# Softmax-weight times value products of a 16-head mixing layer: on VectorE alone instead of divided between VectorE and GpSimd

## The chip, the cores and the metric

The kernel runs on one core of a Trainium2 chip. The metric is the device time in microseconds of one execution, the median over several runs. The engines are TensorE (PE, matmuls into the accumulation memory PSUM), VectorE (DVE), ScalarE (ACT), GpSimd (POOL) and SyncE (SP, which issues the DMAs).

## The reference

Two layers follow each other on x of shape (2, 512, 128), float32. Layer 0 is a modulated linear layer, a layer norm, attention with 8 heads over 512 positions, and a residual. Layer 1 is what the change touches: a modulated linear layer gives every token a key vector of 128 values, which is read as 16 heads of 8; the 16 heads of one token attend to each other; a second modulated linear layer and a mixture of 8 experts (the two best of each token, hidden width 512, gelu) follow, and a residual. The head mixing is, cut from the reference:

```python
kx = modulated_linear(x, s, k_aff_w, k_aff_b, k_w, k_b)
kx = kx.reshape(B, N, H, D)            # H = 16 heads, D = 8
q = k = v = kx
scores = jnp.einsum('bnhd,bnjd->bnhj', q, k) / math.sqrt(D)
A = jax.nn.softmax(scores, axis=-1)
out = jnp.einsum('bnhj,bnjd->bnhd', A, v).reshape(B, N, F)
out = modulated_linear(out, s, o_aff_w, o_aff_b, o_w, o_b)
```

## The kernel before

The 1024 tokens are cut into U = 4 units of 256 tokens, each of TU = 2 tiles of 128 tokens, one token to a partition. No planner orders the work: each engine has its own instruction list, written out by hand, and semaphores tie the lists together.

The head mixing of a unit goes through these steps, all with tokens on partitions. `take_keys` (L1035) copies the keys from PSUM, added to their bias, twice in a row into `K2`, so that a window that starts at head r shows the heads rotated by r. `key_sums` multiplies every head with the heads at rotations 0 to 8 (`key_products`, L222, 1152 products a token): tile 0 on VectorE, tile 1 on GpSimd, which starts as soon as `K2_ok` is set; VectorE sums both (L1045). `mix_scores` lays out the 16x16 scores, and takes and subtracts their maximum (L1052 to L1061). ScalarE takes the Exp (`mix_exp`, L807) and sets `sexp_ok`. `mix_sums` (L1065, L1066) gives the denominators. `mix_values` multiplies the weights with the rotated values, 16 heads x 8 values x 16 rotations = 2048 products a token and tile (`value_products`, L229, into `prod2`), and sums over the rotations (L1075). `mix_normalise` (L1079) multiplies with the reciprocals and sets `mix_ok`. The two factors of L229 are read with steps of 16 and 8 elements, the result is written in one run.

The tile 0 of `prod2` is its own buffer (the trace names it prod), the tile 1 lies in what `qres` held (qres in the trace). In tile 0 VectorE multiplies all 16 heads. In tile 1 it multiplies the first SHARE = 4 heads and GpSimd the other 12 (`second_value_products`), which wait for `sexp_ok`, for the sums of the unit before and for `prod_ok`; VectorE waits for `vprod_ok` ahead of the sum of tile 1.

After the mixing TensorE transposes the result (`mix_back`, L540), ScalarE copies it (L817), TensorE multiplies with `wo1` (`mix_out`, L546), ScalarE writes x2 (L821), and gate, split of x2 into a high and a low part, and the experts of that unit follow. An expert is `up` (L578 to L580, 6 matmuls for each half), gelu on ScalarE (L857), `down` (L598, 8 matmuls for each tile) and an add on VectorE (`add_expert`, L1129) into `acc`. The down products of the first four experts alternate between two PSUM banks, and `free_output` makes `down` of expert e wait for the add of expert e - 2.

The units are staggered. In the pass over unit u the experts of u run beside the head mixing of unit c = u + 1 and the attention of unit v = u + 2. The mixing of unit 0 stands ahead of the passes. In the passes over units 0 and 1, VectorE's list around the mixing is: adds of experts 1 and 2, `mix_sums`, product and sum of tile 0, add of expert 3, product and sum of tile 1, `mix_normalise`. GpSimd adds experts 4 to 7 there (L352) from what ScalarE has scaled, and splits x2. In the pass over unit 2 (mixing of unit 3) there is no attention, and VectorE's list is: `mix_sums`, product and sum of tile 0, adds of experts 0 and 1, product and sum of tile 1, `mix_normalise`, adds of experts 2 and 3. TensorE's list there is: down 1, up 5, down 2, up 6, down 3, up 7, `mix_back`, down 4, `mix_out`, down 5, `gate_scores` and so on.

For unit 0 TensorE's list has between its attention products and the experts: `mix_back`, `mix_out`, the reciprocals of unit 1, and then the score product of unit 2 (L464), which waits for the reload of `qst` and `kst` by 12 DMAs of the second batch.

Of the kernel before, what the change touches and what calls it, by code (L numbers as in the profile page):

```python
# [18 lines left out]
ALU = mybir.AluOpType  # L19
# [8 lines left out]
H1, DH1 = 16, 8  # L28
# [13 lines left out]
TU = 2  # L42
# [24 lines left out]
def build(nc, a, out):  # L67
    with ExitStack() as ctx:
        def sb(name, shape, dt=F32):
            return ctx.enter_context(nc.sbuf_tensor(name, shape, dt))  # L70

        def sem(name):
            return ctx.enter_context(nc.semaphore(name))
# [41 lines left out]
        prod2 = sb("prod2", [P, D, H1])  # L115
# [51 lines left out]
        def take(flat, at, width):  # L167
            return flat[:, at:at + width], at + width
# [15 lines left out]
        sexp, at = take(early_flat, at, TU * H1 * H1)  # L184
        s16, ssub, sexp = (t.rearrange("p (t r h) -> p t r h", t=TU, r=H1) for t in (s16, ssub, sexp))
        w_scratch = prod2[:, :, :].rearrange("p d r -> p (d r)")
        prod2 = [prod2[:, :, :], res_flat[:, 0:D * H1].rearrange("p (d r) -> p d r", d=D)]
# [5 lines left out]
                 "smax_ps smax_red nparts_ok nm_t nmT_ok nm_ld0 nm_ld1 nm_ld2 nm_ld3 nm_ld4 sT_ps exp_ok pv_ps oraw_ok den_ps rec_ok "  # L193
                 "rbc_ok rb_ps onorm_ok ao_ps x1_ok k1_ps K2_ok ssub_ok sexp_ok mixr_ok mix_ok mix_t mixT_ok x2_ps x2_ok g_ps glog_ok "
                 "gsub_ok gexp_ok comb_ok comb_t combT_ok init_ps init_ok h_ps gelu_ok y2_ps acc_ok "
                 "out_st0 out_st1 out_st2 out_st3 dve_chain prod_ok vprod_ok ld_w1 w1_ok x2_split w1_scaled w1_rest w1_high demk_ps sdemk_ok x2_scaled x2_rest x2_high scaled_ok").split()
        s = {n: sem(n) for n in names}

        block = ctx.enter_context(nc.Block())
# [2 lines left out]
        def cols(b, tile=None):  # L202
            return slice(b * T, (b + 1) * T) if tile is None else slice(b * T + tile * P, b * T + (tile + 1) * P)
# [9 lines left out]
        def window(tile, dims, head=0):  # L213

            full = K2[:, tile, :, :]
            return bass.AP(tensor=full.tensor, offset=full.offset + head * DH1, ap=[list(full.ap[0])] + dims)

        SHARE = H1 // 4

        def key_products(engine, tile):  # L220

            return engine.tensor_tensor(prod[:, tile, :, :], K2[:, tile, 0, :].unsqueeze(1).to_broadcast([P, NR, D]),  # L222
                                        window(tile, [[DH1, NR], [1, D]]), ALU.mult)

        def value_products(engine, tile, first=0, end=H1):

            w, n = sexp[:, tile, :, :], end - first
            weights = bass.AP(tensor=w.tensor, offset=w.offset + first, ap=[list(w.ap[0]), [1, n], [0, DH1], [H1, H1]])
            return engine.tensor_tensor(prod2[tile].rearrange("p (h d) r -> p h d r", h=H1)[:, first:end, :, :], weights,  # L229
                                        window(tile, [[DH1, n], [1, DH1], [DH1, H1]], first), ALU.mult)  # L230

        def adds_on_pool(u):

            return u + 2 < U

        def splits_on_pool(u):

            return 0 < u < U - 1
# [73 lines left out]
        @block.gpsimd  # L312
        def _(pool):
            pool.memset(ones[:, :], 1.0).then_inc(s["const_ok"], 1)
            pool.memset(eps_col[:, 0:1], 1e-8).then_inc(s["const_ok"], 1)
            pool.memset(eps_col[:, 1:2], 1e-5).then_inc(s["const_ok"], 1)

            pool.wait_ge(s["ld_early"], 16)
            w = early_in[:, 0:3 * D].rearrange("p (j d) -> p j d", j=3)
            pool.tensor_tensor(sqw, w, w, ALU.mult).then_inc(s["sqw_ok"], 1)  # L320

            pool.memset(vaug[:, :, :, :], 0.0).then_inc(s["vaug_zero"], 1)
            pool.wait_ge(s["vaug_zero"], 1)
            pool.memset(vaug[:, :, :, DH0:DH0 + 1], 1.0).then_inc(s["vaug_ok"], 1)

            for b in range(B):
                pool.wait_ge(s[f"ld_x{b}"], 16)
                pool.wait_ge(s["y_ok"], b + 1)
                pool.tensor_tensor(xy[:, cols(b)], xT[:, cols(b)], y[:, cols(b)], ALU.add).then_inc(s["xy_ok"], 1)
            pool.wait_ge(s["xy_ok"], B)  # L330
            pool.memset(kst[STACK:STACK + 3, :, :], 1.0).then_inc(s["kones"], 1)

            pool.wait_ge(s["ld_w1"], 16)
            pool.wait_ge(s["kones"], 1)
            for c in range(0, E, 2):
                part = w1[:, c:c + 2, :].rearrange("p e f -> p (e f)")
                high, low = (t[:, c:c + 2, :].rearrange("p e f -> p (e f)") for t in (w1h, w1l))
                scaled, rest = (w_scratch[:, i * 2 * F:(i + 1) * 2 * F] for i in range(2))
                pool.tensor_scalar(scaled, part, SPLIT, None, ALU.mult).then_inc(s["w1_scaled"], 1)
                pool.wait_ge(s["w1_scaled"], c // 2 + 1)  # L340
                pool.tensor_tensor(rest, scaled, part, ALU.subtract).then_inc(s["w1_rest"], 1)
                pool.wait_ge(s["w1_rest"], c // 2 + 1)
                pool.tensor_tensor(high, scaled, rest, ALU.subtract).then_inc(s["w1_high"], 1)
                pool.wait_ge(s["w1_high"], c // 2 + 1)
                pool.tensor_tensor(low, part, high.bitcast(F32), ALU.subtract).then_inc(s["w1_ok"], 1)
                pool.wait_ge(s["w1_ok"], c // 2 + 1)
            def add_scaled(u, e):

                k = u * E + e
                pool.wait_ge(s["scaled_ok"], u * (E - RING) + e - RING + 1)  # L350
                pool.wait_ge(s["acc_ok"], k * TU)
                pool.tensor_tensor(acc[:, u % 2, (e + 1) % 2, :, :], acc[:, u % 2, e % 2, :, :], scaled_out[:, e % 2, :, :], ALU.add).then_inc(s["acc_ok"], TU)  # L352
                pool.wait_ge(s["acc_ok"], (k + 1) * TU)


            def second_key_products(c):
                pool.wait_ge(s["K2_ok"], c + 1)
                key_products(pool, TU - 1).then_inc(s["prod_ok"], 1)

            def second_value_products(c):  # L360
                pool.wait_ge(s["sexp_ok"], c + 1)
                if c:
                    pool.wait_ge(s["mixr_ok"], c * TU)
                pool.wait_ge(s["prod_ok"], c + 1)
                value_products(pool, TU - 1, SHARE, H1).then_inc(s["vprod_ok"], 1)
                pool.wait_ge(s["vprod_ok"], c + 1)

            def split_x2(c):

                n = c - 1  # L370
                pool.wait_ge(s["x2_ok"], c + 1)
                pool.wait_ge(s["h_ps"], c * E * 2)
                pool.tensor_scalar(x2s, x2T, SPLIT, None, ALU.mult).then_inc(s["x2_scaled"], 1)
                pool.wait_ge(s["x2_scaled"], n + 1)
                pool.tensor_tensor(x2u, x2s, x2T, ALU.subtract).then_inc(s["x2_rest"], 1)
                pool.wait_ge(s["x2_rest"], n + 1)
                pool.tensor_tensor(x2h[:, :], x2s, x2u, ALU.subtract).then_inc(s["x2_high"], 1)
                pool.wait_ge(s["x2_high"], n + 1)
                pool.tensor_tensor(x2l[:, :], x2T, x2h[:, :].bitcast(F32), ALU.subtract).then_inc(s["x2_split"], 1)
                pool.wait_ge(s["x2_split"], c + 1)  # L380

            second_key_products(0)
            for c in range(U):
                second_value_products(c)
                u = c - 1
                if u >= 0 and adds_on_pool(u):
                    add_scaled(u, RING)
                if splits_on_pool(c):
                    split_x2(c)
                if u >= 0 and adds_on_pool(u):  # L390
                    add_scaled(u, RING + 1)
                    add_scaled(u, RING + 2)
                if c + 1 < U:
                    second_key_products(c + 1)
                if u >= 0 and adds_on_pool(u):
                    add_scaled(u, RING + 3)
# [529 lines left out]
        def _(dve):  # L926
            v_ = nc.vector
            chain = [0]

            def link(ins):  # L930

                chain[0] += 1
                ins.then_inc(s["dve_chain"], 1)
                dve.wait_ge(s["dve_chain"], chain[0])
# [132 lines left out]

            def mix_values(u, t):

                if t < TU - 1:  # L1070
                    link(value_products(v_, t))
                else:
                    link(value_products(v_, t, 0, SHARE))
                    dve.wait_ge(s["vprod_ok"], u + 1)
                v_.tensor_reduce(mixr[:, t, :], prod2[t], AX.X, ALU.add).then_inc(s["mixr_ok"], 1)  # L1075

            def mix_normalise(u):
# [94 lines left out]
            for u in range(U):  # L1172
                c, v = stages(u)
# [98 lines left out]
```

## Time and profile before

| | |
|---|---|
| median of 3 runs | 312.83 us (311.84 to 316.27) |
| span of the profiled execution | 310.8 us |
| time of the profiled execution beside its span | the profile gives the span alone; it lies 2.0 us under the median |
| busy share PE / DVE / ACT / POOL | 77% / 69% / 43% / 31% |
| chain that ended last, by engine | PE 47%, DVE 37%, ACT 6%, issue 5%, POOL 2% |
| mean granted TensorE clock | 0.819 of full speed |

Times in the profile are microseconds from the first instruction unless marked ns. In its groups, "out<-in" names what is written and what is read, with partitions x elements and the number type, and "idle before <-" is the time in which the engine stood still ahead of the instruction, with what ended it. Ends of matmuls are modelled, and durations on POOL are rough.

### The profile page before, as it was taken

How to read it: one execution, taken by the hardware profiler on the slowest of the kernel's cores; microseconds unless marked ns; L12 is line 12 of the kernel's file. 1: busy time of each engine (PE TensorE's matmuls, PEld its weight loads, DVE VectorE, ACT ScalarE, POOL GpSimd, SP SyncE). 2: the span in 40 equal slices, each digit the busy share in tenths (PEclk: the TensorE clock that was granted, in tenths of full speed). 3: DMA queues.
4: the chain of work that ended last, by engine and by line, in shares of the span. 5: the costliest groups of instructions: out<-in, count | busy, mean ns of one | idle time of the engine just before them, and what ended most of it. 6: DMA issues, size and time to landing. Idle time of an engine off the chain costs nothing.

```text
span 310.8 us, 4188 instructions
## 1 busy us (share of the span) xinstructions
PE 238.5 (77%) x1609; PEld 184.7 (59%) x1609; DVE 212.9 (69%) x343; ACT 134.1 (43%) x283; POOL 97.3 (31%) x53
## 2 busy tenths in 40 slices
PE   4939028599877639997857989879399962999996
PEld 3526023234432326786637967756398862998995
DVE  3456997888668969777992497969617799462122
ACT  1311000347256013548652645777156770357540
POOL 4599999500044300300700460042006570000000
PEclk9965555557975865799995999999669997799999
DMA  6604910000070960000000000000000000000000
GB/s 213 269 0 71 114 17 2 2 0 0 2 271 17 124 64 0 0 2 2 3 0 0 2 0 19 3 0 2 0 0 3 18 2 0 0 2 18 2 0 17
DMA packets 5745, 9.82 MB, mean 32 GB/s; under 512 B 790, under 2 KB 4958, under 8 KB 5470
## 3 DMA queue, kind: packets, MB, share of 16 engines
q1 hardware_dynamic: 5726, 9.56, 14.9%
q8 instruction: 12, 0.20, 0.3%
q14 instruction: 7, 0.06, 0.1%
HBM read 5.84 MB, written 0.52 MB: 20 GB/s over the span
## 4 chain that ended last, share of the span: by engine, by line
PE 47%; DVE 37%; ACT 6%; issue 5%; POOL 2%; DMA 1%; DVEq 0%; ACTq 0%; POOLq 0%
PE PB L598 14%; DVE prod L229 11%; PE PB L464 6%; PE PB L578 4%; DVE nmax L1000 4%; PE PB L580 3%; PE PB L579 3%; DVE pT L970 3%; PE PB L445 3%; POOL early L222 2%; DVE mixr L1075 2%; PE PB L482 2%; DVE ssum L1065 1%; DVE parts L963 1%; ACT pT L793 1%
## 5 line engine op out<-in xcount | busy, mean ns | idle before, releaser
L598 PE MATMUL PB<-w,hT 128*128 128x128 f32 x512 | 66.4, 285 | 5.8 <-DVE xT L1129 5.8
L857 ACT ACTIVATE hT<-PB,early_in 128x256 f32<-128x256 f32 x128 | 51.4, 474 | 44.6 <-PE PB L580 44.4
L598 PEld LDWEIGHTS PB<-w,hT 128*128 128x128 f32 x512 | 63.6, 201 | 6.6 <-issue 6.0
L1000 DVE TENSOR_REDUCE nmax<-PB 128x1 f32<-128x512 f32 x64 | 40.6, 684 | 10.2 <-PE PB L464 10.0
L578 PE MATMUL PB<-x2h,w1h 128*128 128x256 f32 x128 | 43.9, 343 | 3.1 <-ACT hT L857 2.8
L793 ACT ACTIVATE pT<-PB 128x512 f32<-128x512 f32 x64 | 35.1, 595 | 11.1 <-PE PB L482 10.8
L579 PE MATMUL PB<-x2l,w1h 128*128 128x256 f32 x128 | 38.3, 299 | 0.0
L580 PE MATMUL PB<-x2h,w1l 128*128 128x256 f32 x128 | 38.3, 299 | 0.0
L229 POOL TENSOR_TENSOR qres<-early 128x1536 f32<-128x1536 f32 x4 | 23.7, 5924 | 45.9 <-ACT early L807 45.9
L1129 DVE SCALAR_TENSOR_TENSOR xT<-PB,comb,xT 128x128 f32<-128x128 f32 x48 | 14.6, 345 | 31.2 <-PE PB L598 31.0
L464 PE MATMUL PB<-kst,qst 96*128 96x512 bf16 x64 | 27.4, 493 | 10.3 <-ACT early L770 7.1
L229 DVE TENSOR_TENSOR prod<-early 128x2048 f32<-128x2048 f32 x4 | 34.0, 8510 | 0.1
L482 PE MATMUL PB<-qst,kst 99*128 99x256 bf16 x128 | 26.4, 322 | 8.4 <-ACT pT L793 8.1
L578 PEld LDWEIGHTS PB<-x2h,w1h 128*128 128x128 f32 x128 | 26.9, 210 | 7.7 <-ACT hT L857 4.8
L222 POOL TENSOR_TENSOR early<-early 128x1152 f32<-128x1152 f32 x4 | 12.5, 3135 | 60.0 <-DVE early L1035 60.0
L579 PEld LDWEIGHTS PB<-x2l,w1h 128*128 128x128 f32 x128 | 26.9, 211 | 0.4
L580 PEld LDWEIGHTS PB<-x2h,w1l 128*128 128x128 f32 x128 | 26.7, 209 | 0.0
L482 PEld LDWEIGHTS PB<-qst,kst 99*128 99x128 bf16 x128 | 10.7, 106 | 21.6 <-ACT pT L793 19.0
L352 POOL TENSOR_TENSOR xT<-xT,parts 128x256 f32<-128x256 f32 x8 | 5.8, 728 | 41.8 <-ACT parts L847 41.2
L464 PEld LDWEIGHTS PB<-kst,qst 96*128 96x128 bf16 x64 | 6.2, 106 | 20.0 <-DVE nmax L1000 9.5
L492 PE MATMUL PB<-pT,vaug 128*32 128x256 f32 x256 | 17.4, 418 | 0.5 <-ACT early L813 0.5
L540 PE MATMUL PB<-late_in,early 128*128 128x128 f32 x8 | 2.4, 404 | 17.6 <-DVE early L1079 17.6
(145 smaller groups left out, 352.2 us busy)
## 6 DMA issues: line engine op xcount, KB each, us to landing
hT<-in_w SPq DMA_DIRECT2D x1, 2048.0 KB, 10.2
w<-in_w SPq DMA_DIRECT2D x1, 2048.0 KB
qst<-parts SPq DMA_DIRECT2D x12, 128.0 KB, 5.1
kst<-parts SPq DMA_DIRECT2D x12, 128.0 KB, 5.9
late_in<-in_late SPq DMA_DIRECT2D x1, 718.0 KB, 6.2
xT<-in_xT SPq DMA_DIRECT2D x2, 256.0 KB, 4.0
out<-xT SPq DMA_DIRECT2D x4, 128.0 KB, 1.8
early_in<-in_early SPq DMA_DIRECT2D x1, 278.5 KB, 3.0
```

Source lines behind the costliest of these rows:

```text
L222: return engine.tensor_tensor(prod[:, tile, :, :], K2[:, tile, 0, :].unsqueeze(1).to_broadcast([P, NR, D]), window(tile, [[DH1, NR], [1, D ...
L229: return engine.tensor_tensor(prod2[tile].rearrange("p (h d) r -> p h d r", h=H1)[:, first:end, :, :], weights, window(tile, [[DH1, n], [1 ...
L464: mm(PB[:, MAXB + n % 2, :], qst[0:STACK, h, queries(u, i)], kst[0:STACK, h, :], start=True, stop=True).then_inc(s["smax_ps"], 1)
L482: last = mm(PB[:, PROBB + n % 2, j * UT:(j + 1) * UT], kst[0:STACK + 3, h, kt * P:(kt + 1) * P], qst[0:STACK + 3, h, queries(u)], start=Tr ...
L492: last = mm(PB[PAD * hh:PAD * (hh + 1), SMALL, 0:UT], vaug[:, b * NT + kt, g * GROUP + hh, :], pT[:, g, hh, kt, :], start=(kt == 0), stop= ...
L578: mm(here, w1h[:, e, cut], x2h[:, :], start=True, stop=False)
L579: mm(here, w1h[:, e, cut], x2l[:, :], start=False, stop=False)
L580: last = mm(here, w1l[:, e, cut], x2h[:, :], start=False, stop=True)
L598: last = mm(PB[:, OUTB[e], t * P:(t + 1) * P], hT[:, k % RING, f, t * P:(t + 1) * P], w2[:, e, f, :], start=(f == 0), stop=(f == FT - 1))
L793: go(pT[:, h // GROUP, h % GROUP, 2 * half:2 * half + 2, :], PB[:, PROBB + n % 2, :].rearrange("p (k t) -> p k t", k=2), ACT.Exp, scale=SC ...
L857: go(hT[:, k % RING, f, :], PB[:, HIDB + f // 2, (f % 2) * UT:(f % 2 + 1) * UT], ACT.Gelu_apprx_tanh, bias=early_in[:, EARLY["b1"]][:, e * ...
L1000: v_.tensor_reduce(nmax[:, u, i, h:h + 1], PB[:, MAXB + n % 2, :], AX.X, ALU.max, negate=True).then_inc(s["smax_red"], 1)
```

## The change

`value_products` loses its range of heads and always multiplies all 16. VectorE calls it for both tiles. GpSimd's `second_value_products` with its three waits goes, and so do the semaphore `vprod_ok` and VectorE's wait for it.

```diff
-        SHARE = H1 // 4
...
-        def value_products(engine, tile, first=0, end=H1):
-            w, n = sexp[:, tile, :, :], end - first
-            weights = bass.AP(tensor=w.tensor, offset=w.offset + first, ap=[list(w.ap[0]), [1, n], [0, DH1], [H1, H1]])
-            return engine.tensor_tensor(prod2[tile].rearrange("p (h d) r -> p h d r", h=H1)[:, first:end, :, :], weights,
-                                        window(tile, [[DH1, n], [1, DH1], [DH1, H1]], first), ALU.mult)
+        def value_products(engine, tile):
+            w = sexp[:, tile, :, :]
+            weights = bass.AP(tensor=w.tensor, offset=w.offset, ap=[list(w.ap[0]), [1, H1], [0, DH1], [H1, H1]])
+            return engine.tensor_tensor(prod2[tile].rearrange("p (h d) r -> p h d r", h=H1), weights,
+                                        window(tile, [[DH1, H1], [1, DH1], [DH1, H1]]), ALU.mult)
...
-            def second_value_products(c):
-                pool.wait_ge(s["sexp_ok"], c + 1)
-                if c:
-                    pool.wait_ge(s["mixr_ok"], c * TU)
-                pool.wait_ge(s["prod_ok"], c + 1)
-                value_products(pool, TU - 1, SHARE, H1).then_inc(s["vprod_ok"], 1)
-                pool.wait_ge(s["vprod_ok"], c + 1)
...
             second_key_products(0)
             for c in range(U):
-                second_value_products(c)
                 u = c - 1
...
             def mix_values(u, t):
-                if t < TU - 1:
-                    link(value_products(v_, t))
-                else:
-                    link(value_products(v_, t, 0, SHARE))
-                    dve.wait_ge(s["vprod_ok"], u + 1)
+                link(value_products(v_, t))
                 v_.tensor_reduce(mixr[:, t, :], prod2[t], AX.X, ALU.add).then_inc(s["mixr_ok"], 1)
```

## Rows read from the trace of the kernel before

**Rows 1.** The page, its chain of work that ended last, by line.

```profile
PE PB L598 14%; DVE prod L229 11%; PE PB L464 6%; PE PB L578 4%; DVE nmax L1000 4%; PE PB L580 3%; PE PB L579 3%; DVE pT L970 3%; PE PB L445 3%; POOL early L222 2%; DVE mixr L1075 2%; PE PB L482 2%; DVE ssum L1065 1%; DVE parts L963 1%; ACT pT L793 1%
```

**Rows 2.** Line 229, its forms: count, shortest/median/longest ns, first and last start.

```profile
L229 POOL TENSOR_TENSOR qres<-early x4: 5887/5920/5967, 97.6 to 249.2; 128x1536 f32<-128x1536 f32 x4
L229 DVE TENSOR_TENSOR prod<-early x4: 8332/8536/8639, 99.0 to 250.5; 128x2048 f32<-128x2048 f32 x4
L229 DVE TENSOR_TENSOR qres<-early x4: 1079/1080/1089, 109.5 to 262.5; 128x512 f32<-128x512 f32 x4
```

**Rows 3.** Timeline of VectorE: start, us, line, operation [idle before <-releaser].

```profile
98.98 8.33 DVE L229 TENSOR_TENSOR prod<-early 128x2048 f32<-128x2048 f32 x1
...
149.55 8.64 DVE L229 TENSOR_TENSOR prod<-early 128x2048 f32<-128x2048 f32 x1
...
207.48 8.62 DVE L229 TENSOR_TENSOR prod<-early 128x2048 f32<-128x2048 f32 x1
...
250.52 8.45 DVE L229 TENSOR_TENSOR prod<-early 128x2048 f32<-128x2048 f32 x1
...
261.21 1.34 DVE L1129 SCALAR_TENSOR_TENSOR xT<-PB,comb,xT 128x128 f32<-128x128 f32 x4
...
266.25 0.60 DVE L1129 SCALAR_TENSOR_TENSOR xT<-PB,comb,xT 128x128 f32<-128x128 f32 x2
```

**Rows 4.** Timeline of GpSimd, key products (L222) and value products (L229).

```profile
89.11 3.67 POOL L222 TENSOR_TENSOR early<-early 128x1152 f32<-128x1152 f32 x1 [30.39 <-DVE early L1035]
97.57 5.92 POOL L229 TENSOR_TENSOR qres<-early 128x1536 f32<-128x1536 f32 x1 [4.78 <-ACT early L807]
129.16 2.58 POOL L222 TENSOR_TENSOR early<-early 128x1152 f32<-128x1152 f32 x1 [25.68 <-DVE early L1035]
148.14 5.97 POOL L229 TENSOR_TENSOR qres<-early 128x1536 f32<-128x1536 f32 x1 [16.39 <-ACT early L807]
...
249.18 5.89 POOL L229 TENSOR_TENSOR qres<-early 128x1536 f32<-128x1536 f32 x1 [4.17 <-ACT early L807]
```

**Rows 5.** Line 222 on VectorE, columns as in rows 2.

```profile
L222 DVE TENSOR_TENSOR early<-early x4: 1357/1358/1358, 89.0 to 240.5; 128x1152 f32<-128x1152 f32 x4
```

**Rows 6.** Groups of VectorE by form: busy us, mean ns | idle before.

```profile
L1061 DVE TENSOR_TENSOR early<-early,smax 128x512 f32<-128x512 f32 x4 | 2.8, 692 | 0.1
...
L1079 DVE TENSOR_TENSOR early<-mixr,srec 128x256 f32<-128x256 f32 x4 | 1.7, 425 | 0.1
```

**Rows 7.** Waits: who waited for whom, us in total, times, longest.

```profile
PE PB L540 <- DVE early L1079: 17.6, 3, 6.5
```

**Rows 8.** Timeline of TensorE's matmuls, columns as in rows 3.

```profile
116.49 1.06 PE L464 MATMUL PB<-kst,qst 96*128 96x512 bf16 x2
...
164.86 0.69 PE L540 MATMUL PB<-late_in,early 128*128 128x128 f32 x2 [5.53 <-DVE early L1079]
...
251.26 0.39 PE L578 MATMUL PB<-x2h,w1h 128*128 128x256 f32 x1 [2.20 <-ACT hT L857]
...
252.80 1.95 PE L598 MATMUL PB<-w,hT 128*128 128x128 f32 x16
...
261.95 3.75 PE L598 MATMUL PB<-w,hT 128*128 128x128 f32 x16 [5.79 <-DVE xT L1129]
...
271.08 0.38 PE L540 MATMUL PB<-late_in,early 128*128 128x128 f32 x2
271.29 1.95 PE L598 MATMUL PB<-w,hT 128*128 128x128 f32 x16
```

**Rows 9.** Stretches: length, busy us of each engine, granted clock, DMA share, GB/s.

```profile
113.00:113.50 0.50, 0.04 (x1) 0.04 (x1) 0.50 (x2) 0.00 (x0) 0.00 (x0) 0.50 0.27 29
161.30:162.30 1.00, 0.00 (x0) 0.00 (x0) 0.96 (x2) 0.00 (x0) 0.00 (x0) 0.75 0.00 0
171.00:173.00 2.00, 2.00 (x15) 2.00 (x15) 0.30 (x2) 0.79 (x2) 0.00 (x0) 0.74 0.00 0
260.00:261.00 1.00, 0.00 (x0) 0.00 (x0) 1.00 (x1) 0.00 (x0) 0.00 (x0) 0.90 0.00 0
```

More of the change, by code:

```diff
@@ L195, in build @@
                  "gsub_ok gexp_ok comb_ok comb_t combT_ok init_ps init_ok h_ps gelu_ok y2_ps acc_ok "
-                 "out_st0 out_st1 out_st2 out_st3 dve_chain prod_ok vprod_ok ld_w1 w1_ok x2_split w1_scaled w1_rest w1_high demk_ps sdemk_ok x2_scaled x2_rest x2_high scaled_ok").split()
+                 "out_st0 out_st1 out_st2 out_st3 dve_chain prod_ok ld_w1 w1_ok x2_split w1_scaled w1_rest w1_high demk_ps sdemk_ok x2_scaled x2_rest x2_high scaled_ok").split()
         s = {n: sem(n) for n in names}
```

## The prediction, made before the changed kernel was run

> **What bounds the kernel now.** I read the page first. The span is 310.8 us and no engine is full: TensorE is busy for 77% and VectorE for 69%. The chain that ended last then says whose work counts, and there a single line of VectorE, L229, holds 11% of the span [rows 1]. L229 is the line of `value_products`. Its forms [rows 2] are three: VectorE multiplies 128x2048 for tile 0 of a unit in 8.5 us and 128x512 for tile 1 in 1.08 us, and GpSimd multiplies the other 1536 of tile 1 in 5.9 us. Four times the work takes eight times as long, which is the oddity of this profile.
>
> The two timelines explain it. GpSimd starts 1.4 us ahead of VectorE each time, because both wait for the same Exp: in unit 0 it runs from 97.57 to 103.49, and VectorE's product from 98.98 to 107.31 [rows 3, 4]. What VectorE still needs once GpSimd has ended is 3.82 us there, 158.19 - 154.11 = 4.08 us in unit 1 and 258.97 - 255.07 = 3.90 us in unit 3. So VectorE makes next to no progress beside GpSimd. The key products show the same thing the other way round: GpSimd's 1152 elements take 2.58 us where VectorE reads nothing of the kind, and 3.67 us where VectorE started its own first [rows 4], longer by 1.09 us, most of VectorE's 1.36 us [rows 5]. The Trainium skill, page "SBUF — State Buffer", section "Who interferes with whom", states this as a rule: when a VectorE instruction with two inputs in SBUF and a GpSimd instruction that reads SBUF meet, the later one is blocked until the earlier is done. By that rule the product alone costs what is left after GpSimd's end, and these rows agree.
>
> Where does the mixing count? TensorE waits for the mixed values (the add at L1079, ahead of the transposes at L540) three times, 17.6 us in total [rows 7]: units 0 to 2. In unit 3 it waits earlier, 5.79 us up to 261.95, for the expert add that stands behind the first product and its sum [rows 8], and is itself late afterwards: the transposes start at 271.08, while VectorE had gone on from the mixing to its next add at 266.25 [rows 3, 8].
>
> **The change, part by part.** *GpSimd's four products go*, 4 x 5.92 us [rows 2]. This is off the path: no wait on `vprod_ok` was the last one, since GpSimd ended 4 us before VectorE's first product did. GpSimd's next work (the expert adds, the key products) waits for later events, so I cost its absence at nothing but the block. One addition and one semaphore wait per unit go with it, at nothing too, hidden behind the same product.
>
> *VectorE's product alone, call it T.* Plain `tensor_tensor` instructions take 692 ns for 512 elements and 425 ns for 256 [rows 6], so 1.04 ns an element and 0.16 us fixed. The strided 512 take 1.08 us, thus 0.92 us beside the fixed part; four times that and 0.16 us is 3.86 us. Bounds: below, the 3.82 us left over in unit 0; above, 4 x 1.08 = 4.33 us. I take T = 3.9 us, since both the scaled row and the leftovers (3.82 to 4.08) lie there. The Trainium skill, "VectorE: DVE Perf Modes", section on the errata of SBUF-source operations, gives a float32 `tensor_tensor` as (N + 151) cycles, 2.29 us for 2048; by that the sum below would be 24 us instead of 11.5. The plain 512 (692 ns) agrees with it and the strided one (1080 ns) does not, so the strided row is what I scale.
>
> *Units 0, 1 and 2.* The first product falls from 8.33, 8.64 and 8.62 us [rows 3] to 3.9, the second rises from 1.08 to 3.9. Net: 4.43 - 2.82 = 1.61 us, 1.92 us, 1.90 us. VectorE runs this without idle time and TensorE stands still behind it, so the mixed values come that much earlier and all that follows hangs on them. In units 1 and 2 the add of expert 3 lies between the products and comes some 4.7 us earlier; its down product is done long before, as TensorE has stopped by 159.33 (164.86 - 5.53). In unit 0 TensorE's next outside condition is the reload of `qst` and `kst`: the DMA share falls to 0.27 in 113.0 to 113.5 [rows 9], while the score product that needs them starts at 116.49 [rows 8] and would start at 114.9. The cover shrinks from about 3 to 1.4 us; past that it would cost its own lateness.
>
> *Unit 3, the largest term.* Its order is product 0, sum, adds of experts 0 and 1, product 1, sum, normalise, adds of experts 2 and 3. The first product falls by 8.45 - 3.9 = 4.55 us, so the first add starts at 256.66 instead of 261.21 and TensorE restarts at 257.40 instead of 261.95. It idles 1.2 us instead of 5.8. In the long gap the granted clock fell from 2.4 to 1.2 GHz (0.90 of full on average in 260 to 261, so at 260.8, 4.6 us after the last matmul) [rows 9], and the 16 matmuls of one down took 3.75 us where they take 1.95 us at the full clock; the 2.20 us gap before 251.26 was followed by matmuls at full speed [rows 8]. So I take the full clock here: two downs of at most 1.95 us and two ups of 1.54 us (251.26 to 252.80) make 7.0 us, and TensorE is ready for the transposes at 264.4. VectorE's mixing is ready 4.55 - 2.82 = 1.73 us earlier than before, just behind that, at 264.6, and its add of expert 2 ends at 266.85 - 1.73 = 265.12. Down 4 waits for that add (it ran from 271.29 before, when the add had long been done [rows 3, 8]) and starts at 265.2. That is 6.1 us earlier; from there on TensorE and what hangs on it move together. What is late next is that add. If the clock were at half all the same, the old 9.13 us from restart to transposes would stand and the gain be 4.55 us.
>
> **Sum.** 1.61 + 1.92 + 1.90 + 6.1 = 11.5 us, or 42.7 - 8T in general (three units give 9.61 - 2T each, unit 3 gives 13.9 - 2T). The span becomes 299.3 us. The median of the runs, 312.83 us, lies 2.0 us above the profiled span, and I carry that over: 301.3 us. At T = 3.82 it is 300.7, at T = 4.33 304.8, and with the half clock in unit 3 as well 305.9. Faster or slower by over 2% (6.3 us), about what a measurement can tell from no change, begins at 306.6 and 319.1 us: T would have to be over 4.55 us for no measurable gain.
>
> **The rivals.** *The clock holds in units 1 and 2* (chance 0.20). TensorE's gaps there shrink from 5.5 to 3.6 us. In unit 1 the clock fell 2.5 us after the last matmul (0.75 in 161.3 to 162.3), in unit 3 4.6 us after it [rows 9], so 3.6 us lies between. For it: that spread. Against it: the gap is still longer than the shorter of the two. Price: after the restart at 164.86 the clock came back at about 172.0 (0.74 in 171 to 173), 7.1 us at half speed, which is up to 3.5 us of pure clock, some 3 us with the waits for ScalarE in it. Both units give 6 us: 295.3 us.
>
> *Unit 3 gives nothing over* (0.08). TensorE's earlier restart meets another wait, or the downs after it are held by what is not earlier. Then units 0 to 2 remain, 5.4 us: 307.4 us, within 2%. Against it: up to the end every later step on the chain waits for TensorE or for VectorE's adds.
>
> *The long product is slow by itself* (0.04). Then GpSimd has nothing to do with the 8.5 us, and a second such product stands in each unit: with T = 8.5 us, 42.7 - 68 = -25.3 us, 338 us, slower. The place is the same line; it decides from T = 5.3 us (no gain), and a measurable loss begins at 6.1 us. For it: no row shows 2048 strided elements without GpSimd beside them. Against it: 1.08 us for 512 with the same strides, and GpSimd's own lengthening in [rows 4].
>
> *The stride costs nothing in the new form* (0.02), as in the page's formula: T = 2.29 us gives 24 us, 288 us. The 1.08 us speak against it.
>
> **How the numbers follow.** The forecast has 0.66: 301.3 us, with its own range of 300 to 306. The range of 295.3 to 306 takes in the clock rival and leaves out 0.14. Faster by over 2%: 0.66 + 0.20 + 0.02 = 0.88. Within 2%: 0.08. Slower: 0.04.
>
> **What would show it.** In the changed profile GpSimd has only its key products and adds after 60 us. Eight VectorE products of 128x2048 stand at 3.8 to 4.3 us each; above 5.3 us the block was not the cause. TensorE's idle time before L540 falls by the terms of units 0 to 2, from 17.6 to 12.2 us, and a short wait of unit 3 joins it. Its gap before the expert add in unit 3 falls from 5.8 to 1.2 us, with no 3.75 us down behind it. If those hold and the time does not follow, the chain has a link I did not see; if the clock reads full after the gaps of units 1 and 2, the time is near 295.

## The result

| | before | changed |
|---|---|---|
| median | 313.36 us (311.84 to 316.27, 4 runs) | 299.39 us (297.94 to 300.48, 4 runs) |
| ratio | | 0.954, 95% interval 0.948 to 0.960 |
| span of the profiled execution | 310.8 us | 298.2 us |
| mean granted TensorE clock | 0.819 | 0.833 |

The change makes the kernel 4.6% faster. The forecast was 301.3 us, in a range of 295.3 to 306. Between the two profiled executions lie 12.6 us where 11.5 were forecast. In a second comparison, with 6 runs of the changed kernel, the ratio was 0.961 (0.958 to 0.965); single runs of this kernel lay between 298.0 and 302.5 us, the shorter ones at the higher mean clock (0.849 at 298.01, 0.834 at 300.27). The ratios leave disturbed runs out, the medians do not.

Line 229 is line 228 now. Its forms in the changed kernel, as in [rows 2] of before (count, shortest/median/longest ns):

```profile
L228 DVE TENSOR_TENSOR prod<-early x4: 3968/3976/4124, 99.6 to 243.5; 128x2048 f32<-128x2048 f32 x4
L228 DVE TENSOR_TENSOR qres<-early x4: 3885/4093/4141, 105.8 to 251.1; 128x2048 f32<-128x2048 f32 x4
```

The product of tile 0 has lost more than half of its 8.5 us, with the same instruction on the same data. That of tile 1 has grown from 1.08 us to the same 4 us. The chain that ended last, by line, against [rows 1]:

```profile
PE PB L588 12%; PE PB L454 6%; DVE prod L228 5%; DVE qres L228 5%; DVE nmax L990 4%; DVE mixr L1061 4%; PE PB L568 4%; PE PB L570 3%; PE PB L569 3%; DVE pT L960 3%; PE PB L435 3%; POOL early L221 2%; PE PB L472 2%; DVE ssum L1055 1%; DVE parts L953 1%
```

The products hold 10% of a shorter span instead of 11%: the mixing is still on the path, only shorter.

The timeline of VectorE, unit 1 in the first five rows and unit 3 in the rest, as in [rows 3]:

```profile
148.79 3.97 DVE L228 TENSOR_TENSOR prod<-early 128x2048 f32<-128x2048 f32 x1
152.80 2.29 DVE L1061 TENSOR_REDUCE mixr<-prod 128x128 f32<-128x2048 f32 x1
155.00 0.60 DVE L1115 SCALAR_TENSOR_TENSOR xT<-PB,comb,xT 128x128 f32<-128x128 f32 x2
155.52 4.14 DVE L228 TENSOR_TENSOR qres<-early 128x2048 f32<-128x2048 f32 x1
...
162.01 0.42 DVE L1065 TENSOR_TENSOR early<-mixr,srec 128x256 f32<-128x256 f32 x1
...
243.46 4.12 DVE L228 TENSOR_TENSOR prod<-early 128x2048 f32<-128x2048 f32 x1
...
249.82 1.34 DVE L1115 SCALAR_TENSOR_TENSOR xT<-PB,comb,xT 128x128 f32<-128x128 f32 x4
251.08 4.09 DVE L228 TENSOR_TENSOR qres<-early 128x2048 f32<-128x2048 f32 x1
...
257.87 1.35 DVE L1115 SCALAR_TENSOR_TENSOR xT<-PB,comb,xT 128x128 f32<-128x128 f32 x4
```

And TensorE, the transposes of units 1 and 2 first, then unit 3, as in [rows 8] (idle time before in brackets):

```profile
162.49 0.69 PE L530 MATMUL PB<-late_in,early 128*128 128x128 f32 x2 [3.91 <-DVE early L1065]
...
217.93 0.44 PE L530 MATMUL PB<-late_in,early 128*128 128x128 f32 x2 [3.88 <-DVE early L1065]
...
250.57 2.02 PE L588 MATMUL PB<-w,hT 128*128 128x128 f32 x16 [1.46 <-DVE xT L1115]
...
258.01 0.44 PE L530 MATMUL PB<-late_in,early 128*128 128x128 f32 x2 [0.80 <-DVE early L1065]
258.62 2.02 PE L588 MATMUL PB<-w,hT 128*128 128x128 f32 x16 [0.17 <-DVE xT L1115]
```

Unit 3 runs as the forecast laid it out. The gap before the down of expert 2 is 1.46 us instead of 5.79, that down takes 2.02 us instead of 3.75, and TensorE then waits 0.80 us for the mixed values and 0.17 us for the add of expert 2.

One row of these holds what the forecast gave to a rival: the transposes of unit 2 take 0.44 us, those of unit 1 0.69 us. The granted clock around them (last three columns: clock, DMA share, GB/s), as in [rows 9]:

```profile
161.00:162.40 1.40, 0.00 (x0) 0.00 (x0) 1.37 (x2) 0.00 (x0) 0.00 (x0) 0.59 0.00 0
162.40:168.00 5.60, 5.51 (x24) 5.42 (x25) 0.30 (x2) 1.74 (x5) 0.00 (x0) 0.50 0.00 0
216.00:217.50 1.50, 0.00 (x0) 0.00 (x0) 1.47 (x2) 0.00 (x0) 0.00 (x0) 1.00 0.00 0
219.00:221.00 2.00, 2.00 (x12) 2.00 (x12) 0.26 (x1) 0.47 (x2) 0.00 (x0) 0.57 0.00 0
```

In unit 1 the clock was down at 1.2 GHz when TensorE came back, and returned to 2.4 GHz at 168.1, 5.6 us after the restart, where it had taken 7.1 us before the change. In unit 2, behind a gap as long, it was still at 2.4 GHz and fell only later, for 3.4 us.

### The profile page after: what moved, and what is told of

Read it like the earlier page. It is cut to its first block, busy times and chain, and to the rows that moved or that the text cites. A ratio compares the mean times of both kernels' runs of the same rounds, so it can differ in the third digit from the quotient of the medians.

```text
span 298.2 us, 4172 instructions
## 1 busy us (share of the span) xinstructions
PE 234.7 (79%) x1609; PEld 180.0 (60%) x1609; DVE 206.5 (69%) x343; ACT 134.2 (45%) x283; POOL 73.6 (25%) x49
## 4 chain that ended last, share of the span: by engine, by line
PE 45%; DVE 39%; ACT 6%; issue 5%; POOL 2%; DMA 1%; DVEq 0%; ACTq 0%; POOLq 0%
PE PB L588 12%; PE PB L454 6%; DVE prod L228 5%; DVE qres L228 5%; DVE nmax L990 4%; DVE mixr L1061 4%; PE PB L568 4%; PE PB L570 3%; PE PB L569 3%; DVE pT L960 3%; PE PB L435 3%; POOL early L221 2%; PE PB L472 2%; DVE ssum L1055 1%; DVE parts L953 1%
## 5 line engine op out<-in xcount | busy, mean ns | idle before, releaser
L588 PE MATMUL PB<-w,hT 128*128 128x128 f32 x512 | 63.3, 276 | 1.6 <-DVE xT L1115 1.6
L588 PEld LDWEIGHTS PB<-w,hT 128*128 128x128 f32 x512 | 60.7, 193 | 2.7 <-ACT hT L847 2.0
L568 PE MATMUL PB<-x2h,w1h 128*128 128x256 f32 x128 | 43.1, 337 | 2.7 <-ACT hT L847 2.4
L783 ACT ACTIVATE pT<-PB 128x512 f32<-128x512 f32 x64 | 35.1, 595 | 12.2 <-PE PB L472 11.9
L568 PEld LDWEIGHTS PB<-x2h,w1h 128*128 128x128 f32 x128 | 26.2, 204 | 7.3 <-ACT hT L847 4.4
L569 PEld LDWEIGHTS PB<-x2l,w1h 128*128 128x128 f32 x128 | 26.3, 205 | 0.4
L228 DVE TENSOR_TENSOR qres<-early 128x2048 f32<-128x2048 f32 x4 | 16.2, 4053 | 0.0
L228 DVE TENSOR_TENSOR prod<-early 128x2048 f32<-128x2048 f32 x4 | 16.0, 4011 | 0.1
L427 PE MATMUL PB<-pT,ones 128*128 128x128 f32 x16 | 4.2, 441 | 11.7 <-DVE pT L960 11.7
## 6 DMA issues: line engine op xcount, KB each, us to landing
hT<-in_w SPq DMA_DIRECT2D x1, 2048.0 KB, 10.4
```

The source lines that it names most:

```text
L568: mm(here, w1h[:, e, cut], x2h[:, :], start=True, stop=False)
L569: mm(here, w1h[:, e, cut], x2l[:, :], start=False, stop=False)
L588: last = mm(PB[:, OUTB[e], t * P:(t + 1) * P], hT[:, k % RING, f, t * P:(t + 1) * P], w2[:, e, f, :], start=(f == 0), stop=(f == FT - 1))
L783: go(pT[:, h // GROUP, h % GROUP, 2 * half:2 * half + 2, :], PB[:, PROBB + n % 2, :].rearrange("p (k t) -> p k t", k=2), ACT.Exp, scale=SC ...
```

## Where the 12.6 us came from

The span can be cut at the start of each unit's first product and at the start of the instruction that finishes the mixed values (L1079, now L1065). In us:

| stretch | before | changed | difference | forecast |
|---|---|---|---|---|
| up to the first product of unit 0 | 98.98 | 99.61 | +0.63 | 0 |
| unit 0, product to mixed values | 14.00 | 12.45 | -1.55 | -1.61 |
| from there to the product of unit 1 | 36.57 | 36.73 | +0.16 | 0 |
| unit 1, product to mixed values | 14.83 | 13.22 | -1.61 | -1.92 |
| from there to the product of unit 2 | 43.10 | 42.26 | -0.84 | 0 |
| unit 2, product to mixed values | 14.81 | 13.18 | -1.63 | -1.90 |
| from there to the product of unit 3 | 28.23 | 26.01 | -2.22 | 0 |
| unit 3, product to the end | 60.31 | 54.74 | -5.57 | -6.1 |

The four stretches with a mixing in them gave 10.4 us of the 11.5 forecast. With T, the product's own time, at the mean of the eight rows, 4.03 us, the prediction's formula 42.7 - 8T gives 10.5. The stretches between, where nothing was changed, gave 2.9 us, and the start took 0.6 back. That start is scatter: with the same code ahead of it, the first product begins between 98.98 and 102.42 us in the traces of all the kernels here.

The 2.9 us go with TensorE's clock. The next table has, for the stretches behind units 1 and 2, their length and in brackets how long the clock stood at 1.2 GHz in them, summed from the granted clock of slices of 1 us. The last three kernels are experiments that follow, with TensorE's list in another order; e11 is the changed kernel once more. In us:

| kernel | behind unit 1 | behind unit 2 |
|---|---|---|
| before | 43.10 (7.7) | 28.23 (7.8) |
| changed | 42.26 (6.1) | 26.01 (3.4) |
| changed again, e11 | 41.25 (3.4) | 26.02 (3.4) |
| other order, e12 | 41.08 (6.8) | 26.32 (6.8) |
| other order and layout, e8 | 39.72 (3.4) | 23.43 (0) |
| other order, unit 0 filled, e10 | 38.61 (0) | 24.48 (3.4) |

The same kernel has both lengths behind unit 1. In e11 the clock was still at 2.4 GHz when TensorE came back, behind a gap of 3.94 us, and it fell later:

```profile
161.49 0.44 PE L530 MATMUL PB<-late_in,early 128*128 128x128 f32 x2 [3.94 <-DVE early L1065]
```

```profile
160.00:161.40 1.40, 0.00 (x0) 0.00 (x0) 1.36 (x2) 0.00 (x0) 0.00 (x0) 1.00 0.00 0
163.00:165.00 2.00, 2.00 (x11) 2.00 (x11) 0.08 (x1) 0.63 (x2) 0.00 (x0) 0.50 0.00 0
```

## The experiments

The theory: a GpSimd instruction that reads the on-chip memory holds off a VectorE instruction with two inputs there, until it is done, and the wait of 4.5 us in tile 0's product is that. The rivals: the product was slow by itself; GpSimd's share slowed it because both read the same tiles, or through the semaphore. Then there is the question of the 2.9 us between.

**e1: GpSimd reads something else.** The diff is against the changed kernel.

```diff
+            def side_product(c):
+                pool.wait_ge(s["sexp_ok"], c + 1)
...
+                high, low = (t[:, 0:5, :].rearrange("p e f -> p (e f)")[:, 0:side_n].bitcast(F32) for t in (w1h, w1l))
+                pool.tensor_tensor(side[:, :], high, low, ALU.add).then_inc(s["side_ok"], 1)
...
```

> The changed kernel, with one instruction added on GpSimd per unit, at the place where its value products were: a sum of two tiles that nobody else writes (2304 elements of w1h and w1l), put where nobody reads it. No part of the result depends on it and VectorE waits for it only a unit later. Theory (GpSimd's reading holds VectorE off, whatever it reads): GpSimd needs some 5.3 us (its 1024-element sums take 2.35 us), starts 1.4 us ahead, so tile 0's product on VectorE is 3.9 us longer than the 3.97 us of the changed kernel, about 7.9 us; tile 1's stays at 4.1 us. That is 4 x 3.9 = 15.6 us on the path, and 3 us more where the clock that held in unit 2 falls again: 315 to 319 us, 1.00 to 1.02 of before. Rival (the product was slow because GpSimd read the same tiles, or because of the wait): tile 0's product stays at 4.0 us and the time at 299 us.

Measured: 317.23 us, ratio 1.011 (1.005 to 1.017). Unit 1, GpSimd first, then VectorE:

```profile
152.67 5.08 POOL L367 TENSOR_TENSOR early<-w1h,w1l 128x2304 f32<-128x2304 f32 x1 [16.44 <-ACT early L808]
```

```profile
154.09 7.69 DVE L229 TENSOR_TENSOR prod<-early 128x2048 f32<-128x2048 f32 x1
...
164.53 3.88 DVE L229 TENSOR_TENSOR qres<-early 128x2048 f32<-128x2048 f32 x1
```

The product ends at 161.78, 4.03 us after GpSimd's end at 157.75: it has done nothing before. Tile 1's product, with GpSimd at rest, takes 3.88 us in the same kernel. No tile is shared with the product, and nobody waits for GpSimd's sum until the next unit's key products, so neither the data nor a semaphore is the cause. One instruction that computes nothing of the result eats the whole gain.

**e2: GpSimd only writes.** As e1, with this in place of the sum:

```diff
+                for i in range(3):
...
+                    pool.memset(side[:, :], 0.0).then_inc(s["side_ok"], 1)
```

> The changed kernel, with GpSimd writing zeros (three memsets of 2304 elements per unit, some 2 us each, 6 us together) at the place where its value products were; it reads nothing. Theory (VectorE's second input and GpSimd's reads share one way in): no conflict, tile 0's product stays at 4.0 us, 299 us, 0.954 of before. Rival (any GpSimd instruction holds VectorE off): tile 0's product rises to 6 to 8.5 us and the time to 307 to 318 us.

Measured: 301.58 us, ratio 0.963 (0.957 to 0.968). Unit 1, GpSimd and then VectorE:

```profile
147.18 6.17 POOL L368 MEMSET early<- 128x2304 f32 x3 [16.44 <-ACT early L809]
```

```profile
148.62 4.00 DVE L229 TENSOR_TENSOR prod<-early 128x2048 f32<-128x2048 f32 x1
```

GpSimd is as busy as before the change and VectorE's product does not see it. It is the reading that holds VectorE off; whether a GpSimd instruction that reads one input does it too was not tried. The 0.963 stands against 0.954 and 0.961 of the changed kernel: no difference that these runs can tell.

**e3: the same division, VectorE first.** The diff is against the kernel before.

```diff
                 pool.wait_ge(s["prod_ok"], c + 1)
+                pool.wait_ge(s["first_ok"], c + 1)
                 value_products(pool, TU - 1, SHARE, H1).then_inc(s["vprod_ok"], 1)
...
-                    link(value_products(v_, t))
+                    value_products(v_, t).then_inc(s["first_ok"], 1)
+                    dve.wait_ge(s["first_ok"], u + 1)
```

> The kernel before, still divided, but GpSimd's share waits until VectorE's product of tile 0 is done. Theory (the later one is held until the earlier is done): tile 0's product takes 4.0 us instead of 8.5; GpSimd's 5.9 us then run beside the sum of tile 0 (2.29 us, one input, not held); VectorE's share of 512 is held until GpSimd's end, about 1.1 + 3 = 4 us in its row. From the start of tile 0's product to the end of the sums it is 4.0 + 5.9 + 1.0 + 2.3 = 13.2 us against 14.8 before and 13.2 changed: about as fast as the changed kernel, 299 to 303 us. Rival (the two share the reads and both go slower, or the long product is slow by itself): tile 0's product stays over 6 us, and with GpSimd's share behind it the time rises above before, 318 us or more.

Measured: 302.13 us, ratio 0.965 (0.959 to 0.970). Unit 1, VectorE and then GpSimd:

```profile
149.38 3.97 DVE L229 TENSOR_TENSOR prod<-early 128x2048 f32<-128x2048 f32 x1
153.38 2.29 DVE L1077 TENSOR_REDUCE mixr<-prod 128x128 f32<-128x2048 f32 x1
155.58 0.60 DVE L1131 SCALAR_TENSOR_TENSOR xT<-PB,comb,xT 128x128 f32<-128x128 f32 x2
156.10 4.37 DVE L229 TENSOR_TENSOR qres<-early 128x512 f32<-128x512 f32 x1
```

```profile
153.52 6.00 POOL L229 TENSOR_TENSOR qres<-early 128x1536 f32<-128x1536 f32 x1 [21.94 <-DVE prod L229]
```

This kernel computes every product where the kernel before did, and is 3.5% faster by a wait. GpSimd's share now lies beside a sum with one input in the on-chip memory (2.29 us, its usual time) and an add that reads PSUM and one such input (0.60 us, its usual time): neither is held. The 512 products are: they end 0.95 us after GpSimd does, and take 4.37 us instead of 1.08. So the division was not wrong for the work that it moved but for what it ran beside.

**e4: the change in unit 3 alone.** Against the kernel before:

```diff
+                if c == U - 1:
+                    return
                 value_products(pool, TU - 1, SHARE, H1).then_inc(s["vprod_ok"], 1)
...
-                if t < TU - 1:
+                if t < TU - 1 or u == U - 1:
                     link(value_products(v_, t))
```

> The kernel before with the change in unit 3 alone; units 0 to 2 stay divided. Theory (in unit 3 TensorE's restart and the mixed values decide, apart from the other units): TensorE's gap ahead of the down of expert 2 falls from 5.8 to 1.5 us with the clock kept at full, and the end comes 5.6 us earlier: 307.8 us, 0.982 of before. Rival (the gains are not separate; unit 3 was saved by the clock that the earlier units left): 1.8 us at most there, 0.994 of before.

Measured: 308.06 us, ratio 0.983 (0.974 to 0.992), where 0.982 was expected; the rival's 0.994 lies just outside. TensorE in unit 3:

```profile
259.03 2.02 PE L600 MATMUL PB<-w,hT 128*128 128x128 f32 x16 [1.45 <-DVE xT L1131]
```

From the first product (251.93) to the end (306.7) it is 54.8 us, against 60.3 before and 54.7 in the changed kernel. The term of unit 3 stands alone.

**e5: the steps moved out of the product.** Against the changed kernel:

```diff
-            weights = bass.AP(tensor=w.tensor, offset=w.offset, ap=[list(w.ap[0]), [1, H1], [0, DH1], [H1, H1]])
+            weights = bass.AP(tensor=w.tensor, offset=w.offset, ap=[list(w.ap[0]), [1, H1], [H1, H1], [0, DH1]])
...
-                                        window(tile, [[DH1, H1], [1, DH1], [DH1, H1]]), ALU.mult)
+                                        window(tile, [[DH1, H1], [DH1, H1], [1, DH1]]), ALU.mult)
```

with the result written, and summed, in the order head, rotation, value.

> The changed kernel with the products of L229 written in the order head, rotation, value instead of head, value, rotation: the values are then read one after the other and the weight is repeated 8 times, no read has a step of 8 or 16 elements, and the sum L1061 reads with a step of 8 instead. Theory (the 4.0 us are the steps in the reads, since 512 plain elements take 692 ns and 512 with steps 1080): the product falls to 2.3 us; the sum rises from 2.29 us towards 3.7 us at most (the sum L1065 with steps of 16 takes 1.03 us for 512). Per tile 0.3 to 1.7 us less, per unit 0.6 to 3.4, in all 2.4 to 13 us: 287 to 298 us. Rival (VectorE does these products at that rate because of their shape of short runs, whatever the steps): product 4.0 us, sum 2.3 to 3.7 us, 299 to 311 us.

Measured: 300.09 us, ratio 0.951 (0.947 to 0.956). Product and sum by form:

```profile
L228 DVE TENSOR_TENSOR prod<-early x4: 2291/2291/2292, 101.6 to 245.0; 128x2048 f32<-128x2048 f32 x4
```

```profile
L1061 DVE TENSOR_REDUCE mixr<-prod x4: 3918/4042/4095, 103.9 to 247.3; 128x128 f32<-128x2048 f32 x4
```

The rival falls: it is the steps that cost, 4.0 us against 2.29 for the same 2048 products. The 2.29 us are what the Trainium skill's page "VectorE: DVE Perf Modes" gives for a float32 `tensor_tensor` of 2048 in its section on the errata of SBUF-source operations, so that formula holds here where the values are read in runs and each weight is repeated, and not with steps of 16 and 8. But the steps cost the sum as much as they had cost the product (4.04 instead of 2.29 us), past the upper end of what I had expected for it, so that product and sum together take 6.3 us per tile in either layout, and the kernel gains nothing that can be told from the changed one (0.951 against 0.954 and 0.961, and in one comparison e8 at 0.943 against e7 at 0.944).

**e6 and e9: TensorE kept busy in the gaps.** Against the changed kernel; e9 has 18 in place of 40.

```diff
+            def fill(c, count):
+                for _ in range(count):
+                    if c == 0:
+                        mm(PB[:, mix_bank(c), 0:P], ones[:, :], ones[:, :], start=True, stop=True)
+                    else:
+                        mm(PB[:, mix_bank(c), 0:UT], w1h[:, 0, 0:P], x2h[:, :], start=True, stop=True)
...
+            fill(0, 40)
             mix_back(0)
...
+                    fill(c, 26)
                     mix_back(c)
```

> The changed kernel with matmuls added that nobody uses, 40 small ones ahead of the transposes of unit 0 and 26 of 128x256 ahead of those of units 1 and 2, in the time in which TensorE waits for the mixed values. Theory (part of what the change gave, 3 us, is the clock that fell later and came back earlier around these gaps): the clock stays at 2.4 GHz through units 0 to 2, the stretches at 1.2 GHz after 112.5, 162.5 and 219.9 us vanish, and the time falls by 3 to 7 us more, 292 to 296 us. Rival (TensorE's clock around these gaps is hidden behind ScalarE and VectorE): the clock is full, the time stays at 299 us.

Measured: 299.65 us, ratio 0.960 (0.953 to 0.966). Nothing gained, but not for the rival's reason alone:

```profile
106.95 9.18 PE L530 MATMUL PB<-ones 128*128 128x128 f32 x80
115.96 0.38 PE L538 MATMUL PB<-late_in,early 128*128 128x128 f32 x2
```

Each of the 40 stands in the trace as two; they ran on for 9.2 us and held the transposes of unit 0 back by 3.9 us (the mixed values were there at 112.03). Less that, the stretch to unit 1's product was 33.8 us instead of 36.7, and the clock at full; but VectorE and the reload had gone on in those 3.9 us, so the 33.8 is a lower bound and not what the clock gives. The mean clock was 0.874. So e9 repeated it with fewer.

> As e6, but with 18 unused matmuls in unit 0 instead of 40: the 40 ran for 9.2 us and held the transposes of unit 0 back by 3.9 us, which hid what the clock gave. At 0.23 us each 18 take 4.1 us and end 1 us before the mixed values. Theory (the clock counts behind unit 0 and in part behind unit 1): from the mixed values of unit 0 to the first product of unit 1 it is 33.8 us instead of 36.7, behind unit 1 1.0 us less, behind unit 2 nothing, since the clock had held there: 3.9 us less than the changed kernel, 295 to 296 us, 0.942 of before. Rival (e6's shorter stretch came from work that had piled up, not from the clock): the stretch is 36 us and more, 298 to 300 us.

Measured: 299.70 us, ratio 0.957 (0.951 to 0.963). The expectation of 295 to 296 us fell. The stretch behind unit 0 was 35.0 us, not 33.8 (the changed kernel has 36.7, and 35.8 in e11). The clock shows one reason:

```profile
111.00:113.00 2.00, 0.87 (x6) 0.44 (x5) 1.43 (x3) 0.17 (x1) 0.00 (x0) 1.00 1.18 112
117.00:119.00 2.00, 1.79 (x7) 0.75 (x7) 2.00 (x4) 1.97 (x5) 0.00 (x0) 0.67 0.00 0
119.00:121.00 2.00, 2.00 (x8) 1.55 (x8) 1.83 (x9) 0.34 (x1) 0.00 (x0) 0.50 0.00 0
161.00:163.00 2.00, 2.00 (x16) 2.00 (x15) 0.26 (x1) 0.38 (x1) 0.00 (x0) 0.77 0.00 0
```

The filling carried the full clock over the gap of unit 0, and it fell at 117.7, with TensorE busy again in the sparse steps behind the mixing; in unit 1 it fell at 162, after a gap of 1 us. The filling moved the fall, it did not prevent it. Another thing comes into the way there, ahead of the score product of unit 2:

```profile
115.29 0.59 PE L454 MATMUL PB<-kst,qst 96*128 96x512 bf16 x2 [0.85 <-issue]
```

No engine ended this idle time, and what stands there in TensorE's list is the wait for the reload of `qst` and `kst`. Whether it cost e9 time is not shown. How much of the time the clock is worth in all is not settled by these two; the table of the stretches, with e8, e10 and e12 in it, settles it for units 1 and 2.

**e7, e8, e10: real work into the gap.** Against the changed kernel, in the passes over units 0 and 1:

```diff
                     up(u, RING + 2)
-                    mix_back(c)
+                    up(u, RING + 3)
                     denominators(v)
-                up(u, RING + 3)
+                    mix_back(c)
+                else:
+                    up(u, RING + 3)
```

> The changed kernel with TensorE's list turned round in the passes over units 0 and 1: the up products of expert 7 and the denominators stand ahead of the transposes of the mixed values instead of behind them, so that TensorE does them while VectorE mixes. Theory: transposes to output product (162.49 to 167.25 us in unit 1, 217.93 to 221.51 in unit 2) shrink to some 1.5 us each, and the gap that lets the clock fall is 1.4 us shorter: 4 to 7 us less, 293 to 295 us. Rival (the steps after the output product wait for something else, so the order is worth nothing): 298 to 300 us.

Measured: 295.94 us, ratio 0.944 (0.938 to 0.951). e8 has this order and the layout of e5:

> The changed kernel with the order of the products of e5 and TensorE's order of e7 together. If both gains are on the path and apart from each other, the time is lower than either by the other's gain: 281 to 292 us. If the mixing falls off the path once TensorE has its work ahead of the transposes, the sum is smaller than the two.

Measured: 295.37 us, ratio 0.943 (0.936 to 0.950): not faster than e7, as e5 had nothing to add. Its TensorE in unit 1:

```profile
162.21 0.44 PE L530 MATMUL PB<-late_in,early 128*128 128x128 f32 x2 [1.13 <-DVE early L1068]
163.12 0.70 PE L536 MATMUL PB<-early,wo 128*128 128x256 f32 x2 [0.47 <-ACT early L809]
```

From the transposes to the output product it is 0.9 us; in the changed kernel it was 4.8 (162.49 to 167.25), with the denominators and the up products of expert 7 in between at half the clock. Behind unit 2 the clock never fell in this execution, and the stretch took 23.4 us. e10 adds e9's 18 matmuls in unit 0 to e7:

> TensorE's order of e7 and the 18 unused matmuls of e9 ahead of the transposes of unit 0. Theory (the two lie in different units and add up): 2.9 us less than e7, 292 to 293 us, 0.935 of before. Rival: no less than e7, 0.944.

Measured: 294.26 us, ratio 0.939 (0.933 to 0.945), the lowest ratio of all. Its interval overlaps e7's, so the filling stays unproven.

**e11 and e12: the two side by side.**

> The changed kernel itself once more, in one call with e12, so that both stand against the same runs of the kernel before: 0.954 of before, 299 to 300 us.

> The kernel of e7 once more, beside e11. Theory (TensorE's work moved into its wait for the mixed values is worth 3 to 4 us): 0.943 of before, 0.011 below e11. Rival (e7's number was the chip's mood, its profiled run took 301.95 us): both at 0.954.

Measured: e11 300.45 us, ratio 0.961 (0.958 to 0.965); e12 297.29 us, ratio 0.944 (0.938 to 0.949). By the ratios the order of e7 makes the changed kernel 1.8% faster (0.944 / 0.961), and the intervals do not touch; by the medians of all six runs of each it is 1.1%. How much it gives hangs on the clock. In the profiled execution of e12 it stood at 1.2 GHz for 6.8 us behind each of units 1 and 2, and nothing is gained there: from the first product to the end it is 197.8 us, against 196.6 in e11. In e8 (with e5's layout besides) and e10 (with unit 0 filled), where the clock fell behind only one of the two units, it is 192.9 and 192.8 us. e11 is 0.007 above the first measurement of the same kernel, which shows how far two comparisons of one kernel can lie apart.

## The prediction, point by point

*What bounds the kernel.* Right. The block was read from the ends of GpSimd's and VectorE's rows [rows 3, 4] and the lengthened key products; e1 and e3 show it directly, e2 shows that writes do not do it.

*GpSimd's work at nothing but the block.* Right: its key products stand and take what they took (3.68, 2.58, 2.57 and 3.71 us in the changed kernel), and e2, with GpSimd kept as busy, is as fast.

*T = 3.9 us.* Nearly: the eight rows lie between 3.88 and 4.14 us, mean 4.03, within the bounds of 3.82 and 4.33. The strided 512 scaled up, 3.86 us, met the row of unit 0, where TensorE was at rest for most of it (3.88); the others are up to 0.26 us longer. Eight times 0.13 us is 1.0 of the 1.1 us by which the four mixing terms fell short. What TensorE does meanwhile has a part in it: tile 1's product took 3.87 to 3.88 us in units 1 and 2 of e1, with TensorE at rest and ScalarE nearly so, 4.10 to 4.14 in the changed kernel, with TensorE busy for three quarters of it, and 4.27 to 4.31 in e6 and e9, with TensorE busy throughout.

*Units 0 to 2.* Right in mechanism: 1.55, 1.61, 1.63 us against 1.61, 1.92, 1.90, by the longer T. The reload of `qst` and `kst` did not come into the way in the changed kernel, but the cover of 1.4 us was taken too large: where TensorE came earlier to the score product, in e9 and e10, it stood still there for 0.85 and 0.84 us, until 1.9 us after the DMA share had fallen. In the changed kernel the share fell at about 113.6 and the score product started at 115.56, so next to nothing was left. That this term held was in part luck.

*Unit 3.* Right: 5.57 us against 6.1, each link in its place, and e4 shows it alone. TensorE's wait ahead of the transposes, over all four units, fell from 17.6 to 13.8 us, 0.80 of it in unit 3; the forecast had 12.2 and a short one.

*The clock in units 1 and 2.* Here a step failed. The likeliest case took the stretches behind the mixing as unchanged; they gave 2.2 us behind unit 2 and 0.8 behind unit 1. The rival with a chance of 0.20 came true for one unit of two, and in e11, the same kernel, for both: there the stretch behind unit 1 was 41.25 us instead of 42.26, so it depends on the execution and not on the code alone. Even where the clock had fallen, behind unit 1, it was back 5.6 us after the restart instead of 7.1, and the likeliest case had put that at nothing.

The rival itself missed in one link. It let a clock that is held over the gap stay up, and took all of the 7.1 us at half speed as saved. In the changed kernel the clock fell after the gap all the same, for 3.4 us, and what was given back was 2.2 us behind unit 2, and in e11 1.9 us behind unit 1. The price of 3 us for a unit that spends no time at 1.2 GHz is borne out: with TensorE's other order the stretch behind unit 2 is 26.3 us in e12, with 6.8 us at 1.2 GHz, and 23.4 us in e8, with none; behind unit 1 it is 41.1 us in e12 and 38.6 in e10. No trace with the changed kernel's own order got there behind units 1 and 2, not even e6 and e9, whose gaps were filled (3.4 us at 1.2 GHz behind each).

*The sum.* The forecast of 11.5 us met a profiled difference of 12.6 by errors of opposite sign, and in that by luck: 1.1 us too much for the products, 2.9 us too little for the clock, and 0.6 us of scatter ahead of the first product.

*The slower rival, T from 5.3 us on.* Excluded by the rows. In e1, where GpSimd's reading makes tile 0's product 7.7 us long, the mean of the eight is 5.8 us, and the kernel is indeed slower than before, by 1.1%; 42.7 - 8 x 5.79 = -3.6 us, also 1.1%. So close a match is chance: of the 5.4 us between the two profiled spans 2.9 lie ahead of the first product, where the code is the same.

## What to carry to other kernels

Before VectorE's work is divided with GpSimd, look at what runs on VectorE in the same microseconds. In every trace here a share that read the on-chip memory with two inputs stopped VectorE's products with two inputs there, and did not lengthen a sum or an add that reads PSUM. The sign in a profile is an instruction whose time is not in proportion to its size, and which ends a fixed time after GpSimd's. And where TensorE waits for such a chain, work that stands behind the wait in its list and does not need it belongs ahead of it: here that was worth another 1.1 to 1.8%, where turning the layout of the products was worth nothing.

## What the runs showed of the hardware that I had not expected

Reads with steps of 8 and 16 float32 elements cost VectorE 1.7 times the time, in a product (4.0 us against 2.29 for 2048) and in a sum (4.04 against 2.29) alike, so turning the layout moves the cost and does not remove it. Such strided instructions also vary with what else runs (3.87 to 4.14 us over the changed kernel and e2, up to 4.31 in e6 and e9) while e5's product without such steps does not (2.27 to 2.29 us). Of what disturbs them the runs show one part: with TensorE kept busy through it, in e6 and e9, tile 1's product in units 1 and 2 is longer by 0.1 to 0.2 us than in the changed kernel.

The clock of TensorE did not follow from the length of the gap alone: gaps of 3.91 and 3.88 us in one execution left it at 1.2 GHz once and at 2.4 GHz the other time, a gap of 3.94 us in e11 left it at 2.4, and in e9 it fell after a gap of 1 us. A clock that is up at the end of a gap can fall behind it: it did so for 3.4 us behind unit 2 of the changed kernel, and for 6.8 us in e12. What decides was not found.
